# A hybrid conv and attention kernel: layer norm of the causal attention read from PSUM, one fold and the dense value weights placed elsewhere

## What was changed

The eight groups of small products that fold the value weights with the dense weights leave units 5 and 7 of the sampling, and all four now stand between the corner sums of the sixth and of the seventh unit; ScalarE copies them out behind the last unit's exponential, not ahead of it. The split product called "linear middle" moves behind the second corner sums, and two products of zeros stand ahead of "linear low" where three stood behind it. The causal layer norm reads the transposed `x2` in bank 5 of PSUM; TensorE transposes `x2` a second time into bank 1, and ScalarE copies that to `x2t`, which is read again only at the layer's end. In the last stage the second half's fold goes ahead of the first half's parity products, behind one product of zeros where two stood.

```diff
@@ -319,10 +319,10 @@
                    + f" mixed{L - 2} inv0 w4p{L} values{L} psum{L} inv1 mixed{L - 1} att0 mixed{L} att1")
 
         t1 = Steps(sem("tensor_corner_sums"), f"corners{L - 2} corners{L - 1}")
-        t2 = Steps(sem("tensor_conv"), "attT proj poolred katt conv x2T")
-        a2 = Steps(sem("scalar_conv"), "attT xsum poolred kexp y1")
+        t2 = Steps(sem("tensor_conv"), "attT proj poolred katt conv x2T x2Tb")
+        a2 = Steps(sem("scalar_conv"), "attT xsum poolred kexp y1 x2t")
         v2 = Steps(sem("vector_conv"), "x1 stats moments eps offmean poolbd xpad kmax "
-                   + " ".join(f"mix{k}_{i}" for i in range(3) for k in range(4)) + " kinv bmix bsum ksum binv bcent bscale bshift x2 ones x2t")
+                   + " ".join(f"mix{k}_{i}" for i in range(3) for k in range(4)) + " kinv bmix bsum ksum binv bcent bscale bshift x2 ones")
         LN = "sum cen sq var ln "
         v3 = Steps(sem("vector_attn"), LN + "kc " + " ".join(f"first{b} second{b}" for b in range(B)) + " pt0 pt1 pt3 sinv ctx x3")
@@ -341,7 +341,7 @@
                    + " q0 q1 q2 q3 kv0 kv1 q4 q5 q6 q7 kv2 kv3 den dsum "
                    + "ex0 ex1 ex2 ex3 ex4 ex5 ex6 ex7 out0 fold0 out1 fold1")
 
-        tw = Steps(sem("tensor_weights"), "m1 wd0 wd1 m2 wd2 wd3 l1 l2 sel")
+        tw = Steps(sem("tensor_weights"), "m1 m2 wd0 wd1 wd2 wd3 l1 l2 sel")
         aw = Steps(sem("scalar_weights"), "bias nident mh mm ml wv lh lm ll scaled taps")
         vz = Steps(sem("vector_select"), "z zmax zneg zinv soft zgt zeq zeqlt zadd rank hard diff w lenp length win wrow wcol wpick nwpick")
@@ -816,8 +816,8 @@
                     if u + 1 < T and i == 2:
                         own_one_hots(u + 1)
 
+            unit_exp(T - 1)
             dense_values()
-            unit_exp(T - 1)
             split(lin3, 1, lin_ps, "lm", "l1")
             split(lin3, 2, lin_ps, "ll", "l2")
@@ -835,6 +835,8 @@
             act.wait_ge(v2.sem, v2["bshift"])
             nc.scalar.activation(y1, ps[:, 4, 0:N], ACT.Relu, bias=bshift[:], scale=katt[:, 0:1])\
                 .then_inc(a2.sem, a2.step("y1"))
+            act.wait_ge(t2.sem, t2["x2Tb"])
+            copy(x2t[:], ps[:, 1, 0:N], a2, "x2t")
 
             act.wait_ge(tw.sem, tw["sel"])
@@ -1337,11 +1339,9 @@
             nv.tensor_tensor(out=x2, in0=x1[:], in1=y1, op=ALU.add).then_inc(v2.sem, v2.step("x2"))
             nv.memset(vt1[:, :, C:C + 1], 1.0).then_inc(v2.sem, v2.step("ones"))
             dve.wait_ge(t2.sem, t2["x2T"])
-            nv.tensor_copy(x2t[:], ps[:, 5, 0:N]).then_inc(v2.sem, v2.step("x2t"))
-            dve.wait_ge(v2.sem, v2["x2t"])
-
-
-            layernorm(x2t[:], v3, "rstd2")
+
+
+            layernorm(ps[:, 5, 0:N], v3, "rstd2")
             dve.wait_ge(t3.sem, t3["kc"])
             nv.tensor_copy(kc, ps[:, 2, 0:N]).then_inc(v3.sem, v3.step("kc"))
@@ -1361,6 +1361,7 @@
             nv.tensor_tensor(out=tok(ctx_n), in0=weighed[:, :, 0:C], in1=rep(sinv[:], C), op=ALU.mult)\
                 .then_inc(v3.sem, v3.step("ctx"))
             dve.wait_ge(v3.sem, v3["ctx"])
+            dve.wait_ge(a2.sem, a2["x2t"])
             nv.tensor_tensor(out=x3t, in0=x2t[:], in1=ctx_n, op=ALU.add).then_inc(v3.sem, v3.step("x3"))
             dve.wait_ge(v3.sem, v3["x3"])
@@ -1687,13 +1688,10 @@
                         ins = mm(dense_ps[out, 1, at], p3["bv"][rows, 3 * hg:3 * hg + 1].broadcast_to([D, C]), dense)
                     ins.then_inc(tw.sem, tw.step(f"wd{r}"))
 
-                if u == 5:
+                if u == "dense":
                     pe.wait_ge(d_l3, 5 * 16)
-                    values_by_dense(0)
-                    values_by_dense(1)
-                elif u == 7:
-                    values_by_dense(2)
-                    values_by_dense(3)
+                    for r in range(4):
+                        values_by_dense(r)
                 elif u == "selection":
                     pe.wait_ge(vz.sem, vz["nwpick"])
@@ -1751,11 +1749,12 @@
             pe.wait_ge(s_ge, groups(T - 1))
             pe.wait_ge(s_pv, T - 2)
             corners_of(L - 2)
-            weights_prepared("linear middle")
+            weights_prepared("dense")
             pe.wait_ge(s_pv, T - 1)
             corners_of(L - 1)
+            weights_prepared("linear middle")
+            occupied_after(v1, (f"values{L}", 2), bank=6)
             weights_prepared("linear low")
-            occupied_after(v1, (f"values{L}", 3), bank=6)
             occupied_after(v1, (f"mixed{L - 1}", 3), bank=6)
             for h in range(NH):
@@ -1786,6 +1785,9 @@
             for h in range(NH):
                 ins = nc.tensor.transpose(ps[:, 5, h * P:(h + 1) * P], x2[:, h * P:(h + 1) * P], ident)
             ins.then_inc(t2.sem, t2.step("x2T"))
+            for h in range(NH):
+                ins = nc.tensor.transpose(ps[:, 1, h * P:(h + 1) * P], x2[:, h * P:(h + 1) * P], ident)
+            ins.then_inc(t2.sem, t2.step("x2Tb"))
             weights_prepared("selection")
 
@@ -1794,7 +1796,7 @@
                 for cols in (slice(0, P), slice(2 * P, 3 * P)):
                     mm(ps[:, 4 + b, cols], ident, p2["causal"][:, cols], start=cols.start == 0, stop=False)
 
-            occupied_after(v2, ("x2t", 3), bank=7)
+            occupied_after(v3, ("sum", 3), bank=7)
             pe.wait_ge(d_l2, 16)
             masked(0)
@@ -2036,9 +2038,9 @@
             fold(0)
             outputs(6)
             pe.wait_ge(d_parity, 16)
+            occupied(1, 1)
+            fold(1)
             by_parity(0)
-            occupied(2, 1)
-            fold(1)
             occupied(4, 1)
             by_parity(1)
```

## What the kernel has to compute

```python
def _layernorm_t(v, eps=1e-5):            # over the 32 channels of a token
    m = jnp.mean(v, -1, keepdims=True); s = jnp.var(v, -1, keepdims=True)
    return (v - m) / jnp.sqrt(s + eps)

x = x + L0_deformable_attention(group_norm(x))   # samples k and v at learned offsets, 4 corners each
x = x + L1_dynamic_conv(group_norm(x))
t = to_tokens(x)
t = t + L2_causal_attention(_layernorm_t(t))
t = t + L2_mixture_of_experts(_layernorm_t(t))
t = t + L3_linear_attention(_layernorm_t(t))     # its value and dense weights have no function between them
t = t + L3_spectral_filter(_layernorm_t(t))      # Toeplitz products over even and odd tokens
```

## The kernel as it stood

| | before |
|---|---|
| time, median of three runs | 205.34 us (205.08 to 205.57) |
| the profiled execution's own time, and its span | 206.56 us, 204.6 us |
| TensorE busy | 179.0 us (87%) |
| VectorE busy | 150.2 us (73%) |
| ScalarE busy | 97.1 us (47%) |
| GpSimd busy | 41.2 us (20%) |
| chain of waits, by engine | TensorE 60%, VectorE 22%, ScalarE 6%, issue 6% |

### Profiler output for the unedited kernel

The page is one execution under the profiler, slowest core; times in us unless marked ns, Lnnn a source line. Parts: engine busy times, 40 slices in busy tenths (PEclk is TensorE's granted clock), DMA queues, the critical chain, the costliest instruction groups (busy, mean ns, idle before and its releaser), DMA issues.

```text
span 204.6 us, 6980 instructions
## 1 busy us (share of the span) xinstructions
PE 179.0 (87%) x3066; PEld 132.3 (65%) x3066; DVE 150.2 (73%) x333; ACT 97.1 (47%) x235; POOL 41.2 (20%) x43
## 2 busy tenths in 40 slices
PE   7799989798988999988698899689996969978994
PEld 2577759798987989964244685235355638656972
DVE  2789999779999999979787266596499848647201
ACT  2752998588779588532102360110599510026200
POOL 5881000005504513550100300332100000110000
PEclk9999999999999999999999999969999999999999
DMA  5930254545545340000044130000310090000000
GB/s 177 307 127 2 61 189 118 188 166 192 148 146 197 112 151 3 7 1 0 12 158 128 28 97 18 0 3 10 77 42 3 5 208 17 0 0 3 3 0 26
DMA packets 9202, 16.02 MB, mean 78 GB/s; under 512 B 2536, under 2 KB 3912, under 8 KB 9044
## 3 DMA queue, kind: packets, MB, share of 16 engines
q1 hardware_dynamic: 9028, 15.28, 24.5%
q10 hardware_dynamic: 144, 0.30, 0.4%
HBM read 15.15 MB, written 0.42 MB: 76 GB/s over the span
## 4 chain that ended last, share of the span: by engine, by line
PE 60%; DVE 22%; ACT 6%; issue 6%; POOL 2%; DMA 2%; POOLq 1%; DVEq 0%
PE ps L1566 58%; DVE arena L1463 3%; POOL rstd L595 2%; DVE arena L1460 2%; DMA cst<-in_cst 2%; ACT onehot L859 1%; ACT table L657 1%; DVE arena L445 1%; DVE onehot L1090 1%; ACT arena L657 1%; ACT arena L741 1%; DVE dots L1111 1%; DVE arena L464 1%; DVE arena L1550 1%; DVE arena L1070 1%
## 5 line engine op out<-in xcount | busy, mean ns | idle before, releaser
L1566 PE MATMUL ps<-table,onehot 128*128 128x64 bf16 x1728 | 52.4, 193 | 4.5 <-issue 2.8
L1566 PEld LDWEIGHTS ps<-table,onehot 128*128 128x128 bf16 x1728 | 51.2, 98 | 5.7 <-issue 5.0
L1566 PE MATMUL ps<-spare 128*128 128x512 bf16 x119 | 34.3, 415 | 4.6 <-ACT onehot L657 2.3
L464 POOL TENSOR_TENSOR arena<-arena,w4p 128x1152 f32<-128x1152 f32 (+1 forms) x8 | 18.7, 2333 | 56.8 <-DVE w4p L452 55.5
L741 ACT ACTIVATE arena<-ps 128x512 f32<-128x512 f32 (+1 forms) x40 | 21.5, 552 | 13.5 <-PE ps L1566 13.4
L1566 PEld LDWEIGHTS ps<-spare 128*128 128x128 bf16 x119 | 10.8, 106 | 21.0 <-issue 5.8
L1566 PE MATMUL ps<-arena 128*32 128x66 f32 (+6 forms) x388 | 20.9, 254 | 1.3 <-DVE arena L1463 1.2
L657 ACT ACTIVATE arena<-ps 128x512 f32<-128x512 f32 (+4 forms) x17 | 7.2, 465 | 30.5 <-PE ps L1566 25.8
L595 POOL TENSOR_TENSOR rstd<-lvar,cst 128x4 f32<-128x4 f32 (+1 forms) x7 | 7.8, 1110 | 65.1 <-DVE lvar L959 53.3
L1566 PEld LDWEIGHTS ps<-arena 128*32 128x32 f32 (+3 forms) x388 | 17.1, 130 | 5.1 <-issue 1.6
L1090 DVE TENSOR_SCALAR onehot<-indexb,cst 128x2304 bf16<-128x2304 bf16 (+1 forms) x24 | 17.1, 746 | 0.0
(11 more groups left out here) (280 smaller groups left out, 307.5 us busy)
## 6 DMA issues: line engine op xcount, KB each, us to landing
indexb<-index_rows SPq DMA_DIRECT2D x20, 288.0 KB, 3.4
stu_fq<-index_rows SPq DMA_DIRECT2D x8, 288.0 KB, 3.5
arena<-in_toep SPq DMA_DIRECT2D x2, 514.0 KB, 6.0
l<-in_l SPq DMA_DIRECT2D x1, 646.5 KB
stu_fq<-in_stu SPq DMA_DIRECT2D x1, 560.0 KB, 3.7
onehot<-in_l3w SPq DMA_DIRECT2D x1, 512.0 KB
table<-stu_mixed SPq DMA_DIRECT2D x4, 128.0 KB, 2.2
l<-in_l SPq DMA_DIRECT2D x1, 384.0 KB, 6.0
```

The source lines that it names most:

```text
L464: return engine.tensor_tensor(out=values_of(u).rearrange(order, n=4, d=HC)[:, ds], in0=samples(u, 1).rearrange("p m (d n) -> p d m n", n=4 ...
L1566: return nc.tensor.matmul(out_ap, lhsT, rhs, start=start, stop=stop)
```

## Forecast, written ahead of the run

The prediction took the engine named by the chain of waits not to be the only one near its limit in each place; -0.9 - 0.05 - 0.4 = -1.35 us gave 204.0 us, range 203.2 to 205.1 us.

## Measured

The edit saved 0.57% of the run time.

The kernel after takes 204.0 us (median of 20 runs, 202.05 to 205.06), the kernel before 205.4 us (20 runs); the ratio is 0.9943 with a 95% interval of 0.9916 to 0.9969, so between 0.64 and 1.73 us come off 205.4 us. The ratio is taken over the fast executions alone, so it is not the quotient of the two medians. The profiled execution of after took 202.3 us with a span of 200.4 us, that of before 206.56 us with 204.6 us: two single executions differ by 4.2 us, three times what the medians differ by. The first reading is therefore which part of the 4.2 us lies where the code was changed.

A forecast was written before the change was run, and what follows sets the result against it.

The forecast's parts named there:

- Sampling, forecast -0.9 us: Sampling: about 1.0 us gained from moving the small products out, less 0.1 us for the serial splits.
- That VectorE and not TensorE limits the middle units: Sampling: VectorE has almost no idle time in the middle units, 0.23 us and 0.87 us ahead of two keys products.
- the ceiling: Sampling: moving the small products out can give at most 0.23 + 0.87 = 1.10 us, however much TensorE sheds.
- The 0.1 us taken off for the two splits: Behind the sampling units: serial middle and low splits use up TensorE's 0.98 us idle ahead of the transposes, costing 0.1 us.
- the strongest way to end slower: Serial splits hold attention transposes, ScalarE's low copy precedes attention's, second transposes delay causal norm: about 205.9 us; chance slower 0.08.
- Causal norm, forecast -0.05 us: Causal norm: a 0.43 us copy leaves VectorE's path, but TensorE becomes the bound, so about -0.05 us.
- That TensorE would become the bound: Causal norm: two more transposes enter TensorE's stream, which then bounds the norm's transposes at 115.09 instead of 115.14.
- TensorE's slack: Causal norm: TensorE had only 0.30 us idle ahead of the transposes at 115.14.
- the second pair of transposes cost (forecast 0.25 us): Causal norm: two more transposes on TensorE, estimated at 0.25 us from the pair's 0.44 us with its fill.
- Last norm, forecast -0.4 us: Last norm: the second fold, awaited 0.90 us by VectorE, comes sooner, but displaced products limit the gain to about 0.4 us.
- forecast 0.75 us: Last norm: the second fold, put ahead of the parity products, comes some 0.75 us sooner.
- the displaced parity and zero products would hold the transposes: Last norm: displaced parity products push the zero products towards the transposes, which had 0.60 us idle before them.

## Looking back

### Why the prediction held in its sum and not in its terms

The main cause of the measured gain (204.0 us against 205.4 us, ratio 0.9943, interval 0.9916 to 0.9969) is that VectorE's chain waits less for TensorE in the sampling (0.46 us) and for the second fold in the last norm (0.59 us), and that a copy leaves the chain of the causal norm (0.30 us): 1.35 us in the traces. The forecast was 204.0 us, with 0.9 + 0.05 + 0.4 = 1.35 us. That the sums agree is luck: three mis-sized terms cancel.

Two instructions of the sampling come up below. The keys product is VectorE's multiplication of a unit's sampled keys with the queries (128x1152). GpSimd's half product multiplies weights and sampled values for half of the seventh unit's columns. The products that fold the value weights with the dense weights run in four groups, of which two had stood ahead of the sixth unit's products and two ahead of the eighth and last unit's.

- Sampling, forecast -0.9 us, measured -0.46 us from the fourth unit's keys product to ScalarE's copy of the transposed attention. That VectorE and not TensorE limits the middle units was right: with the products and splits of the weights moved alone, and the norms left as they were, this stretch went from 38.76 to 38.24 us, though the last two groups of products alone had held TensorE for 0.82 us. The step that failed is the ceiling, which counted the 0.87 us that VectorE idled ahead of its last keys product as time to win. GpSimd's half product runs there (87.64 to 89.05 us before, 85.97 to 87.39 us after), and the keys product ended 1.21 us behind GpSimd's end in both, with a wait ahead of it or with a longer duration (1.73 us before, 2.33 us after). With two of the four groups put back ahead of the last unit the wait came back (0.86 us) and the stretch stayed at 38.34 us; with GpSimd's half product moved behind the keys product the latter fell to 1.36 us. In that last run the stretch still took 38.35 us, as TensorE's corner sums then waited for GpSimd's later end. What the change did return is 0.46 us in the sixth (0.27 us) and seventh (0.19 us) units, from the two groups that no longer stand ahead of the sixth unit's products; GpSimd's half product comes as much sooner, since it waits for VectorE's weights.
- The 0.1 us taken off for the two splits that now run in series was not needed: from the end of the last keys product to the copy of the attention it is 7.75 us before and 7.74 us after, and the transposes wait 0.34 us for VectorE. With that the strongest way to end slower, splits that hold the attention's transposes, falls too.
- Causal norm, forecast -0.05 us, measured -0.30 us (5.45 to 5.15 us from the x2 transposes to the copy of the normed tokens). That TensorE would become the bound was right: VectorE's norm ended 0.46 us sooner, and the transposes then followed TensorE's mask products with no idle time. The term that was mis-sized is TensorE's slack. It was read as 0.30 us from the idle time ahead of the transposes' matmul row, whose predecessor's end is modelled; the row of their weight load showed 0.49 us. Less the 0.23 us that the second pair of transposes cost (forecast 0.25 us), that leaves 0.26 us, near the measured 0.30 us.
- Last norm, forecast -0.4 us, measured -0.59 us (7.74 to 7.15 us from the first half's product with cos and sin to the copy of the turned rows). The second half's addition came 0.67 us sooner (forecast 0.75 us). The step that failed is that the displaced parity and zero products would hold the transposes: these wait for VectorE in both kernels, their weight load 1.09 us before and 0.25 us after.

With the products of the weights put back into the sampling units and the changes to the two norms kept, the norms' stretches took 5.15 and 7.14 us, and the kernel took 0.9917 of the time of before (0.9879 to 0.9954); with the products moved alone it took 0.9962 (0.992 to 1.0003). These times do not show what each part gives, since the first is lower than that of the whole change; the stretches do, as they repeat within 0.11 us over six traces.

### What to carry to other kernels

Before an idle stretch of VectorE is counted as time to win, see what GpSimd does there: here an instruction with two operands in SBUF that started earlier beside a large GpSimd product only became longer, and its end stayed where GpSimd's end put it. Read TensorE's slack from the row of the weight load as well as from that of the matmul. When two single profiles differ by more than the timed medians, cut them at marks that both share, and credit the change with those stretches alone that hold changed code.

### What the runs showed of the hardware

VectorE instructions with two operands in SBUF stood still while GpSimd ran one of its large products (128x576 or 128x1152), and the profile counts that as their own duration. The kernel before shows it in the middle of the sampling as well; the small multiplication first alone, then beside a GpSimd product that ends at 48.95 us:

```profile
39.83 0.31 DVE L1117 TENSOR_TENSOR dots<-dots,w 128x144 f32<-128x144 f32 x1
...
46.32 2.63 POOL L464 TENSOR_TENSOR arena<-arena,w4p 128x1152 f32<-128x1152 f32 x1 [30.02 <-DVE w4p L452]
...
47.44 1.67 DVE L1117 TENSOR_TENSOR dots<-dots,w 128x144 f32<-128x144 f32 x1
```

It takes 0.31 us and 1.67 us, and in the second case ends 0.16 us behind GpSimd's end. The Trainium skill, SBUF — State Buffer, section "Who interferes with whom", states that a VectorE instruction with two SBUF inputs contends with a GpSimd instruction that reads SBUF, that the shared ports are an exclusive lock in which the order of issue decides who blocks, and that on trn2 a reduction never contends. For GpSimd's products the traces agree: the keys product went from 2.33 to 1.36 us with GpSimd out of its way, and the reduction beside GpSimd's product stayed at 1.35 us. Beside GpSimd's short power (128x4, from 127.39 us in the kernel before, 1.01 us long) no hold shows: VectorE's instructions with two SBUF inputs at 127.54 and 127.86 us took 0.29 us each, as those at 126.37 and 126.69 us without GpSimd. That VectorE holds GpSimd in the same way no run here shows.

TensorE's clock in the expert layer differs from one execution to another of the same code: it fell to 0.54 of full speed in 135 to 138 us of the kernel before, and stayed at 1.00 there in the kernel after, behind the same 2.28 us of idle time. It cost 1.67 us in that layer, more than the change gave. All six traces have the same 2.28 us of idle time there; the clock fell in four of them and stayed at 1.00 in two. In 20 executions of the kernel after, the four with a mean granted clock of 1.0 have a median of 202.47 us, and the twelve near 0.99 have 204.0 us. What decides whether it falls was not tried.

The start of the fourth unit's keys product scatters from 57.68 to 59.35 us over the six profiles and follows no edit. It goes with TensorE's idle gaps among the sampling products ahead of it, which add up to 1.45 us in the earliest and 2.99 us in the latest and keep that order in all six. What makes these gaps is not shown: most end without a releaser in the profile.
